# Attention slots with one run of projection matmuls: turns of the unit three back, sums over V a slot later

### What does this kernel compute?

```python
def attention(query, ctx):                  # 32 x 128 x 1024 each
    Q, K, V = query @ Wq + bq, ctx @ Wk + bk, ctx @ Wv + bv
    # 8 kv heads, each with 4 query heads, 32 features per head
    w = softmax(einsum('bhgqd,bhkd->bhgqk', Q, K) / sqrt(32))
    y = einsum('bhgqk,bhkd->bhgqd', w, V)
    return y @ Wo + bo

x = x + tanh(g_xattn) * attention(layernorm(x), ctx)
x = x + tanh(g_ffn) * (layernorm(x) @ weight.T + bias + lora(layernorm(x)))
```

### What was edited?

The turns take the unit three back instead of two back and stand directly behind the scores. All six projection matmuls of a slot follow in one run, behind the sums where the slot has them. The sums over V, and the steps of ScalarE and VectorE that write `atT`, are in slots 3 and 7 instead of 2 and 6. Both copies of the turned probabilities follow the unit three back. VectorE's addition to the residual (`attended`) stays in slots 6 and 0.

```diff
     def attention(a):
         for s in range(UNITS):
             scores(a, s)
-            fill(a, s, 0)
-            if s == 6:
+            turn_probs(*unit_of(a, s - 3))
+            if s == 7:
                 sum_values(a, 0)
-            if s == 2:
+            if s == 3:
                 sum_values(a + (-1), 1)
-            turn_probs(*unit_of(a, s - 2))
             if a.at(BATCHES) and s == 5:
                 turn_x2(Step(0))
+            fill(a, s, 0)
             fill(a, s, 1)
...
             exponentials(a, s)
-            if s == 6:
+            if s == 7:
                 at_high(a, 0)
-            if s == 2:
+            if s == 3:
                 at_high(a + (-1), 1)
-            copy_probsT(*unit_of(a, s - 2))
+            copy_probsT(*unit_of(a, s - 3))
...
             if s == 6:
                 attended(a + (-1), 0)
+            if s == 7:
                 at_low(a, 0)
-            if s == 2:
+            if s == 3:
                 at_low(a + (-1), 1)
-            copy_probsT(*unit_of(a, s - 2))
+            copy_probsT(*unit_of(a, s - 3))
```

### What does the profiler show before the change?

The page is one execution under the profiler, slowest core; times in us unless marked ns, Lnnn a source line. Parts: engine busy times, 40 slices in busy tenths (PEclk is TensorE's granted clock), DMA queues, the critical chain, the costliest instruction groups (busy, mean ns, idle before and its releaser), DMA issues.

```text
span 1706.5 us, 33876 instructions
## 1 busy us (share of the span) xinstructions
PE 1670.8 (98%) x11140; PEld 1433.5 (84%) x11140; DVE 946.0 (55%) x1901; ACT 710.9 (42%) x2627; POOL 503.3 (29%) x408
## 2 busy tenths in 40 slices
PE   6899999999999999999999999999999999999999
PEld 5899999999999877777777777777668888888887
DVE  7554444444443466666666666666654444444442
ACT  4122222222222677777777777777621111111110
POOL 4231113111311455555555555555420000000000
PEclk9999999999999999999999999999999999999999
DMA  7755665566556865655555555556532222222221
GB/s 262 235 184 161 205 199 172 160 188 214 164 172 167 266 153 155 156 161 161 149 147 147 147 147 150 156 155 155 157 123 75 74 74 74 74 74 74 74 78 45
DMA packets 155492, 251.08 MB, mean 147 GB/s; under 512 B 18145, under 2 KB 106081, under 8 KB 155458
## 3 DMA queue, kind: packets, MB, share of 16 engines
q1 hardware_dynamic: 155458, 250.63, 50.2%
HBM read 170.86 MB, written 79.72 MB: 147 GB/s over the span
## 4 chain that ended last, share of the span: by engine, by line
PE 94%; DVE 3%; DMA 2%; ACT 1%; issue 0%; SPq 0%; POOL 0%; ACTq 0%; DVEq 0%
PE bank L585 30%; PE bank L644 21%; PE bank L707 21%; PE bank L609 7%; PE bank L598 6%; PE bank L625 4%; PE bank L691 2%; PE bank L678 2%; PE bank L714 1%; PE bank L713 1%; DMA queries<-q_ring_lo 1%; DVE wide_lo L893 0%; ACT probs L812 0%; DMA raw_x<-in_x_t 0%; DMA cT_raw<-in_ctx 0%
## 5 line engine op out<-in xcount | busy, mean ns | idle before, releaser
L812 ACT ACTIVATE probs<-bank,neg_max 128x128 f32<-128x128 f32 x1024 | 362.8, 367 | 190.5 <-DVE neg_max L1041 190.3
L1277 POOL TENSOR_TENSOR probs<-probs,inv_sum 128x512 f32<-128x512 f32 x256 | 266.5, 1041 | 354.6 <-DVE inv_sum L1047 354.6
L585 PE MATMUL bank<-xT_hi,wide_hi 128*128 128x256 f32 x1024 | 293.0, 286 | 7.9 <-DVE q_ring_lo L933 4.3
L585 PE MATMUL bank<-xT_hi,wide_lo 128*128 128x256 f32 x1024 | 291.5, 285 | 0.0
L585 PE MATMUL bank<-xT_lo,wide_hi 128*128 128x256 f32 x1024 | 291.4, 285 | 0.0
L1038 DVE TENSOR_REDUCE row_max<-bank 128x4 f32<-128x512 f32 x256 | 175.7, 686 | 94.4 <-PE bank L598 94.4
L812 ACT ACTIVATION_READ_ACCUMULATOR probs<-bank,neg_max 128x1 f32 x1024 | 208.0, 203 | 0.0
L585 PEld LDWEIGHTS bank<-xT_hi,wide_hi 128*128 128x128 f32 x1024 | 198.3, 194 | 8.7 <-DVE q_ring_lo L933 4.5
L789 ACT ACTIVATE q_ring_hi<-bank,bq_col 128x256 fp32r<-128x256 f32 x128 | 60.6, 475 | 331.9 <-PE bank L585 323.2
L585 PEld LDWEIGHTS bank<-xT_hi,wide_lo 128*128 128x128 f32 x1024 | 198.4, 194 | 0.0
L585 PEld LDWEIGHTS bank<-xT_lo,wide_hi 128*128 128x128 f32 x1024 | 198.3, 194 | 0.0
(11 more groups left out here) (129 smaller groups left out, 3607.7 us busy)
## 6 DMA issues: line engine op xcount, KB each, us to landing
q_stack<-queries SPq DMA_DIRECT2D x96, 512.0 KB, 6.9
cT_raw<-in_ctx SPq DMA_DIRECT2D x32, 512.0 KB, 6.4
x_nat<-in_x SPq DMA_DIRECT2D x32, 512.0 KB, 6.6
raw_x<-in_x_t SPq DMA_DIRECT2D x32, 512.0 KB, 6.9
queries<-q_ring_hi SPq DMA_DIRECT2D x64, 256.0 KB, 2.6
queries<-q_ring_lo SPq DMA_DIRECT2D x64, 256.0 KB, 2.7
raw_x<-in_x SPq DMA_DIRECT2D x32, 512.0 KB, 8.6
attended<-x_out SPq DMA_DIRECT2D x32, 512.0 KB, 8.0
```

Source lines behind the costliest of these rows:

```text
L585: mm = nc.tensor.matmul(out, weights, data, start=(r == 0), stop=(r == GROUP_MM - 1))
L812: ins = nc.scalar.activation(m.probs[s % 4][:, j, :], m.score_ps[s % 2][:, j * P:(j + 1) * P], ACT.Exp, bias=m.neg_max[:, s, j:j + 1], sca ...
L1277: nc.gpsimd.tensor_tensor(m.probs[s % 4][:, :, :], m.probs[s % 4][:, :, :], m.inv_sum[:, s, :].unsqueeze(2).broadcast_to([P, GROUPS, P]), ...
```

### What were the times without the change?

| | |
|---|---|
| Time, median of 3 | 1706.33 us (1704.44 to 1706.64) |
| Profiled execution | 1708.32 us, span 1706.5 us |
| TensorE matmul (PE) busy | 1670.8 us, 98% |
| TensorE weight load (PEld) busy | 1433.5 us, 84% |
| VectorE (DVE) busy | 946.0 us, 55% |
| ScalarE (ACT) busy | 710.9 us, 42% |
| GpSimd (POOL) busy | 503.3 us, 29% |
| Chain that ended last | PE 94%, DVE 3%, DMA 2%, ACT 1% |
| of it PE L644 (output projection) | 21% |

### What did the forecast say?

TensorE was taken as the limit of the attention stage. From 1706.3 us, minus 12 us for the single run, plus 22 us for waits of 0.7 us in 31 batches, came 1716 us, range 1692 to 1738 us.

### What happened to the run time?

The kernel now needs 1.7% more time.

The changed kernel takes 1735.57 us (median of 4, 1734.33 to 1737.07) against 1706.49 us in the same comparison: ratio 1.0172, 95% interval 1.0155 to 1.019. It is 29.1 us slower.

The account below looks back on a forecast made before the run.

Parts of the forecast that it names:

- The direction: Whole kernel: slower, 1716 us against 1706.3; slower by over 0.2% had chance 0.63, within 0.2% 0.10.
- The wait at half 1: Slot 4's projection: atT wanted at 4.12 us, atT_lo ends at 4.32, so TensorE waits 0.2 us.
- 0.39 us for the scores: Slot with sums: scores' 0.39 us, with turns' 0.36, makes the projection want atT about 0.75 us later.
- The wait at half 0: Slot 0 of the next batch: TensorE waits an estimated 0.5 us, with VectorE and GpSimd work delaying the sums.
- The gain of the single run: TensorE's six projection matmuls in one run: 0.05 us x 8 slots x 31 batches = 12 us gained.
- the junction behind the turns: Projection run behind the turns: first matmul holds its successor 0.31 us against 0.23; removing this saves 0.08 us.
- The short matmuls side by side: Turns directly behind scores: first weight load no longer hidden by a long matmul, about 0.03 us taken back.
- The way to the other side: Exponentials start earlier, atT is ready, 0.08 us saved in 248 slots: 20 us, 1686 us; faster by over 0.2%: 0.27.

### Why was the prediction right in its direction and wrong in its size?

**The main cause.** The turns and the sums over V moved a slot later, and the output projection that reads the sums did not; and the last copy of turned probabilities that the sums need moved into slot 6, behind the residual addition that stayed there. In the changed kernel TensorE waits 0.58 us in slot 7 for the last copy of the turned probabilities, 0.28 us in slot 0 and 0.09 us in slot 4 for the low part of the sums, 0.95 us in all in a batch that was 20.56 us long and had only about 0.07 us of such waits (slot 6 at 3.49 us against slot 2 at 3.42). That these waits are the loss was shown by taking them away: with two reorderings on ScalarE and VectorE alone, the high part of the sums ahead of the exponentials and the copy ahead of the residual addition, and TensorE's new order kept, the time fell from 1735.57 to 1700.37 us, 5 us (0.3%) under the kernel before. With TensorE's old order put back and the sums left where the change put them, it rose to 1750.98 us.

**The direction, and the reason for it.** The forecast was that the output projection would wait for the sums at slot 0 and slot 4, that TensorE sets the time and gives nothing back, and that the waits outweigh the gain. That is what happened, though the largest wait, the one in slot 7, is of the sums themselves and not of the projection. The forecast was +10 us, measured were +29.1 us.

**The wait at half 1** (slot 4, for the second half of the sums) was worked out as 0.2 us and measured 0.09, 3 us less over the batches. The low part of the sums came 4.25 us into slot 3 (forecast 4.32), and its reader was due at 4.22 (forecast 4.12), since the slot with sums did not become shorter. The forecast's 0.39 us for the scores stood in no row that it named, but the trace of the kernel before has it, 904.91 - 904.52. It also has the 0.29 us by which the first projection matmul behind the scores holds the next (905.20 - 904.91), against 0.23 behind that:

```profile
904.91 0.45 PE L644 MATMUL bank<-wkv_hi,atT_hi 128*128 128x512 f32 x1
905.20 0.39 PE L644 MATMUL bank<-wkv_lo,atT_hi 128*128 128x512 f32 x1
905.43 0.39 PE L644 MATMUL bank<-wkv_hi,atT_lo 128*128 128x512 f32 x1
```

**The wait at half 0** (the first half of the sums, read from slot 0) was set at 0.5 us and measured 0.86, in two places: 0.58 us in slot 7, where the sums wait for the copy, and 0.28 us in slot 0. This is the step that failed: 0.36 x 31 = 11 us of the 19 us that the forecast was short. Its parts had been named, the bias addition on GpSimd, the residual addition and the copy of the turned probabilities on VectorE, but their sum was an estimate and not carried through from slot 5 to slot 7. In the trace of the kernel before, the maxima's scaling in slot 5 is already held for 1.45 us (0.17 elsewhere), and the copy that the sums need then stood a slot earlier, ahead of the residual addition. Carried through, the chain in the changed kernel is: scaling done at 825.01, exponentials, reciprocal 826.58, residual addition 826.76, copy to 828.11, sums 828.25. With the bias addition cut to 8 of 1024 columns and the rest of the change kept, the time fell by 23.6 us to 1712.01 us, and slot 7 from 4.07 to 3.44 us.

**The gain of the single run**, 0.05 us in each of 8 slots, 12 us, was too large. A plain slot gained 0.025 us (2.275 to 2.25), a slot with sums nothing (3.42 and 3.49 before, 3.44 and 3.48 once nothing waits), so 6 x 0.025 x 31 = 5 us at best. The changed kernel keeps 0.95 - 0.84 = 0.11 us a batch beside its waits, 3 us, 9 less than forecast. This term was mis-sized too. The term had counted the junction behind the turns as removed (0.31 us from its first matmul to the next, against 0.23 in the stream: 0.08); but that junction stays, and the one behind the scores goes (0.29 against 0.23 us, 0.06). The short matmuls side by side then cost 0.03 us more, as set. With TensorE's old order in the kernel that has both reorderings it took 1708.61 us instead of 1700.37; by the lengths of its slots 5 to 6 us of that are waits that came back, so the single run is worth 2 to 3 us there.

**Left out of the sum:** 2.3 us between the last scores and the first matmul of the feed-forward layer (27.6 against 25.3 us). The turns and sums of the last batch come a slot later there, and nothing lies beside them; that this is the reason is not shown, but in the kernel with both reorderings, whose sums are as late, the stretch is still 27.1 us.

**The way to the other side** was that the sums are ready in time and 20 us are gained. With the sums made ready in time by the two reorderings, the kernel gained 5 us.

**One expectation fell on the way.** The copy ahead of the residual addition was to give 14 to 18 us, since it ends TensorE's wait in slot 7. Alone it gave 2.6 us, as slot 0 grew by 0.48 us: the maxima behind the two operations on VectorE, the exponentials and the high part behind those still set when the projection may start. With that chain cut the same edit was worth 17.8 us.

**What held the scaling of the maxima.** It lasted from 823.51 to 825.01 while GpSimd's bias addition ran from 822.60 to 824.98, and 0.17 us each time in the kernel whose addition was short. The Trainium skill, SBUF — State Buffer, section "Who interferes with whom", says that VectorE's tensor_scalar can take the port pair that it shares with GpSimd, and that the instruction that comes second waits for the whole of the first. The trace agrees: 1.50 us instead of 0.17, ending 0.03 us behind GpSimd. The scaling of the next slot shows it again: 0.47 us, ending at 826.23, 0.02 us behind GpSimd's division.

### What carries over to other kernels?

When a step of a pipelined loop moves a slot later, list who reads its result and by when, and carry the whole chain from the last late event through every engine's own order to that reader; do not set a size for the part that is hard to follow. An engine that takes its work in order makes a result late by what stands ahead of it: here the high part of the sums (atT_hi) stood behind four exponentials that could start later without a wait of TensorE. And a wait removed ahead of a chain that ends later only moves to that chain's end: look for the last deadline, and cut there first.

### What did the runs show of the hardware that was not expected?

Scores and turns one behind the other cost 822.96 - 822.19 = 0.77 us for eight short matmuls, 0.10 each, and the first of the 512-column matmuls behind them holds the next back for 823.28 - 822.96 = 0.32 us instead of 0.23. Both groups in one place save just 0.025 us of 2.275. The Trainium skill, TensorE: Matmul & The Clock Gate, section "Back-to-back issue gap", gives about 81 ns for a matmul of 128 columns with its weight load and 131 ns for one of 512 columns in a steady stream; here, with these types and at a granted clock of 1.00, they take 0.10 and 0.23 us, and the measurement decides.

The record of a held instruction shows no idle time ahead of it: the 1.50 us of neg_max, the scaling of the maxima, stand as its own duration. Only its longest against its median, or the same line of a kernel in which GpSimd does less, shows that it was held.
